# Bias of the experts' up layer as a row of the weights

## What was changed

The last of the 128 input features is dropped: since a normed row sums to zero, its value is minus the sum of the others, so the last feature's weights are subtracted from the other 127 rows of W1, and the row that comes free holds the bias. The input's last feature is set to one in the copy out of PSUM (a scale of 0 and a bias of 1 in the last partition). To have the last feature's weights in 127 partitions, they are loaded with a broadcasting DMA for three experts at a time, and VectorE subtracts them ahead of the centring. The bias matmuls of the up layer, the centring of b1, and b1's part of the bf16 split go.

```diff
--- before.py
+++ after.py
@@ -1605,8 +1605,8 @@
         O, W1, W2 = R["O"], R["W1"], R["W2"]
         room = Room(W2[:, EARLY:NE].rearrange("p e c d -> p (e c d)"))
         W = Routes(room, 2)
-        bf = room.take(FF + EB * D)
-        bsum = room.take(1)
+        bf = room.take(EB * D)
+        WL = [hot.rearrange("p a s -> p (a s)").rearrange("p (e f) -> p e f", f=FF) for hot in W.HOT]
         pS = [ctx.enter_context(nc.psum_tensor(f"s_ps{i}", [P, 2 * CH], F32)) for i in range(RING)]
         acc = [ctx.enter_context(nc.psum_tensor(f"s_acc{i}", [P, CH], F32)) for i in range(2)]
         output_bank = lambda hu: pS[BUFFER["output", hu]][:, 0:CH]
@@ -1614,8 +1614,10 @@
         late_bank = lambda i: pS[BUFFER["late", i]][:, 0:CH]
         scores, exp_done, av_done, v_staged, acc_read, tr_mm, o_done, rec_done = (sem("s_" + n) for n in (
             "scores", "exp_done", "av_done", "v_staged", "acc_read", "tr_mm", "o_done", "rec_done"))
-        v_zero, c_done, w_in, b_in, b_done, one_done, split_done = (sem("s_" + n) for n in (
-            "v_zero", "c_done", "w_in", "b_in", "b_done", "one_done", "split_done"))
+        v_zero, c_done, w_in, b_in, wl_zero, one_done, split_done = (sem("s_" + n) for n in (
+            "v_zero", "c_done", "w_in", "b_in", "wl_zero", "one_done", "split_done"))
+        wl_in, wl_read = [sem(f"s_wl_in{i}") for i in range(2)], sem("s_wl_read")
+        wl_unit = lambda n: (n // 2 + 1) * NQ + 1 + n % 2
         vs, again = sem("s_vec"), sem("s_again")
         exact = ExactMaxima(nc, R, S, Room(*(e[:].rearrange("p a s -> p (a s)") for e in E)), pS, sem, again)
         block = ctx.enter_context(nc.Block())
@@ -1653,12 +1655,21 @@
                 sp.dma_start(W2[:, es].rearrange("p e c d -> p (e c) d"),
                              A["w2"][es].rearrange("e (c p) d -> p (e c) d", p=P)).then_inc(R["w2_in"], 16)
 
+            def w1_last(n):
+                if n >= 2:
+                    sp.wait_ge(wl_read, n - 1)
+                else:
+                    sp.wait_ge(wl_zero, 2)
+                for e in range(3):
+                    sp.dma_start(WL[n % 2][0:P - 1, e, :], A["w1_last"][3 * n + e].partition_broadcast(P - 1)
+                                 ).then_inc(wl_in[n % 2], 16)
+
             exact.sync(sp)
             load(0, 1)
             sp.dma_start(R["wo"][:], A["wo_t"]).then_inc(w_in, 16)
             sp.dma_start(R["bo"][:], A["bo"].partition_broadcast(P)).then_inc(w_in, 16)
             sp.dma_start(R["wg"][:], A["w_gate"]).then_inc(w_in, 16)
-            sp.dma_start(bf, A["b12"]).then_inc(b_in, 16)
+            sp.dma_start(bf, A["b2"]).then_inc(b_in, 16)
             sp.dma_start(R["lnh"][:], A["ln_hid"]).then_inc(R["ln_in"], 16)
             for b in range(B):
                 stored(b)
@@ -1670,6 +1681,9 @@
                     w1(slice(6 * n - 9, 6 * n - 6))
                 if n in (6, 7):
                     w2(slice(3 * n - 18, 3 * n - 15))
+                for i in range(NE // 3):
+                    if n == wl_unit(i):
+                        w1_last(i)
                 if n % NQ == NQ - 1 and n >= 2 * NQ - 1:
                     token_rows(sp, R, n // NQ - 1)
             sp.wait_ge(split_done, 6)
@@ -1716,7 +1730,10 @@
                 pool.wait_ge(one_done, q + 1)
                 nc.gpsimd.affine_select(out=I3[:], in_=I3[:], compare_op=ALU.not_equal, fill=1.0, base=-32 * q,
                                         pattern=[[-1, NE]], channel_multiplier=1).then_inc(one_done, 1)
-            pool.wait_ge(b_done, 1)
+            for i in range(2):
+                nc.gpsimd.memset(WL[i], 0.0).then_inc(wl_zero, 1)
+            nc.gpsimd.tensor_scalar(R["c_keep"], R["ident"][:, P - 1:P], -1.0, 1.0, ALU.mult, ALU.add).then_inc(one_done, 1)
+            pool.wait_ge(b_in, 16)
             nc.gpsimd.tensor_copy(BS[:], bf).then_inc(split_done, 1)
             pool.wait_ge(split_done, 1)
             nc.gpsimd.tensor_tensor(bf, bf, BS[:], ALU.subtract).then_inc(split_done, 1)
@@ -1728,7 +1745,7 @@
             pool.wait_ge(split_done, 5)
             nc.gpsimd.tensor_copy(BS[64:P, :], bf[64:P, :]).then_inc(split_done, 1)
             pool.wait_ge(split_done, 6)
-            pool.wait_ge(one_done, 4)
+            pool.wait_ge(one_done, 5)
             pool.wait_ge(c_done, 4)
 
             pool.wait_ge(R["ln_in"], 16)
@@ -1807,9 +1824,14 @@
                         chain.read(p, 2)
                         chain.read(p, 3)
                     if 1 <= k <= 4 and 1 <= hu <= 2:
-                        e = 6 * (k - 1) + 3 * (hu - 1)
+                        n = 2 * (k - 1) + hu - 1
+                        e = 3 * n
                         if e == 0:
                             v.wait_ge(R["w_in"], 16 * 8)
+                        v.wait_ge(wl_in[n % 2], 48 * (n // 2 + 1))
+                        nc.vector.tensor_tensor(W1[:, e:e + 3, :], W1[:, e:e + 3, :], WL[n % 2], ALU.subtract
+                                                ).then_inc(wl_read, 1)
+                        v.wait_ge(wl_read, n + 1)
                         c.mark(centre(W1[:, e:e + 3, :], wsum[:, e:e + 3]))
                     if (k, hu) == (5, 0):
                         choice.gates()
@@ -1821,8 +1843,6 @@
             stage(0)
             stage(1)
             v.wait_ge(w_in, 48)
-            v.wait_ge(b_in, 16)
-            centre(bf[:, 0:FF].unsqueeze(1), bsum).then_inc(b_done, 1)
             for k in range(HB):
                 half(k)
 
@@ -2174,11 +2194,8 @@
                         pe.wait_ge(hs_done, m - 1)
                     experts = range(n % NB * EB, (n % NB + 1) * EB)
                     for q, e in enumerate(experts):
-                        mm(pH[m % 2][32 * q:32 * q + 32, :], XT[n % 2][:, j * P + 32 * q:j * P + 32 * q + 32],
-                           W1[:, e, :], start=True, stop=False)
-                    for q, e in enumerate(experts):
-                        last = mm(pH[m % 2][32 * q:32 * q + 32, :], I3[:, e:e + 1].broadcast_to([P, 32]),
-                                  BS[:, 0:FF], start=False, stop=True)
+                        last = mm(pH[m % 2][32 * q:32 * q + 32, :], XT[n % 2][:, j * P + 32 * q:j * P + 32 * q + 32],
+                                  W1[:, e, :], start=True, stop=True)
                     last.then_inc(h_mm, 1)
 
             def h_transposes(m, c):
@@ -2199,7 +2216,7 @@
                         pe.wait_ge(ys_done, m - 1)
                     else:
                         pe.wait_ge(R["pos_read"], GR - 1 + m)
-                    mm(out[0:ROWS, :], I3[:, eb:eb + 1].broadcast_to([P, ROWS]), BS[:, FF:FF + EB * D],
+                    mm(out[0:ROWS, :], I3[:, eb:eb + 1].broadcast_to([P, ROWS]), BS[:],
                        start=True, stop=False, skip_group_check=True)
                 pe.wait_ge(ht_done, FC * m + c + 1)
                 for e in range(EB):
@@ -2254,7 +2271,8 @@
                 act.wait_ge(xt_mm, n + 1)
                 if n >= 2:
                     act.wait_ge(h_mm, TPB * (n - 1))
-                nc.scalar.copy(XT[n % 2][:], pX[:, 0:TPB * P]).then_inc(xt_done, 1)
+                nc.scalar.activation(XT[n % 2][:], pX[:, 0:TPB * P], ACT.Identity, bias=ident[:, P - 1:P],
+                                     scale=R["c_keep"]).then_inc(xt_done, 1)
 
             def hidden(n):
                 if n + 1 < NU:
@@ -2519,7 +2537,7 @@
         consts = sb("consts", [P, 8])
         R = {
             "X": sb("x_res", [P, T, D]), "ident": sb("ident", [P, P]), "ones": sb("ones", [P, P]),
-            "c_eps": consts[:, 0:1], "c_eps2": consts[:, 1:2], "c_ln_eps": consts[:, 2:3],
+            "c_eps": consts[:, 0:1], "c_eps2": consts[:, 1:2], "c_ln_eps": consts[:, 2:3], "c_keep": consts[:, 3:4],
         }
         flag = sb("flag", [1, 8], I32)
         R["flag"] = flag[0:1, 0:1]
@@ -2556,7 +2574,7 @@
         R["IDX"], R["G128"], R["G96"] = sb("rows_of", [P, GR, 2, NT], I32), sb("gate_of", [P, GR, NT]), sb("gate_96", [P, GR, NE])
         R["take"], R["lnh"] = sb("take", [P, T, 2], I32), sb("ln_hid", [P, 2, GR, FC])
         R["XS"] = [sb(f"x_in{i}", [P, TPB, D]) for i in range(NXS)]
-        R["BS"], R["I3"] = sb("bias_split", [P, FF + EB * D], BF16), sb("expert_hot", [P, NE], BF16)
+        R["BS"], R["I3"] = sb("bias_split", [P, EB * D], BF16), sb("expert_hot", [P, NE], BF16)
         R["O"], R["SO"] = sb("l_o", [P, TH, D]), sb("l_so", [P, TH, D])
         R["wo"], R["bo"], R["wg"] = sb("l_wo", [P, P]), sb("l_bo", [P, P]), sb("l_wg", [P, NE])
         R["l_lg"], R["l_st"] = sb("l_lg", [P, TH, NE]), sb("l_st", [P, TH, 6])
@@ -2606,12 +2624,12 @@
     got["wo_t"] = f(a["L1_attn_Wo"].T)
     got["bo"] = f(a["L1_attn_bo"])
     got["w_gate"] = f(a["L1_ffn_Wg"])
-    got["w1"] = f(a["L1_ffn_W1"])
+    got["w1"] = f(np.concatenate([a["L1_ffn_W1"][:, :D - 1], a["L1_ffn_b1"][:, None]], axis=1))
+    got["w1_last"] = f(a["L1_ffn_W1"][:, D - 1])
     got["w2"] = f(a["L1_ffn_W2"])
```

(5 more changed lines are left out.)

## What the kernel has to compute

```python
xg = x.reshape(bsz, H, n, d).transpose(1, 0, 2, 3).reshape(H, S, d)   # x has been layer-normed: its mean is 0

def moe_apply(x, combine, dispatch, W, b):
    disp = jnp.einsum('sec,sd->ecd', dispatch, x)
    h = jnp.einsum('ecd,edf->ecf', disp, W) + b[:, None, :]
    return jnp.einsum('sec,ecf->sf', combine, h)

def per_group(xf, lw, lb):
    combine, dispatch = top2_dispatch(xf, Wg, C)
    h = moe_apply(xf, combine, dispatch, W1, b1)      # d 128 -> 512, the up layer; b1 is not zero
    h = layer_norm(h, lw, lb)
    h = jax.nn.relu(h)
    return moe_apply(h, combine, dispatch, W2, b2)    # 512 -> 128
```

## Baseline

| what | value |
|---|---|
| time, median of 3 runs | 1069.93 us (1068.2 to 1072.45) |
| the profiled execution's own time | 1064.53 us |
| its span in the profile | 1062.8 us |
| TensorE busy, matmuls | 890.3 us (84%) |
| ScalarE busy | 782.6 us (74%) |
| VectorE busy | 569.4 us (54%) |
| GpSimd busy | 358.1 us (34%) |
| chain that ended last, by engine, as the page has it | DMA 10%, POOL 8%, issue 6%, PE 4%, DVE 3%, ACT 0% |
| 350 to 450 us (scores): ScalarE, TensorE, VectorE busy | 99.13, 95.82, 43.72 us of 100 |
| 850 to 900 us (experts): TensorE, GpSimd, ScalarE busy | 45.90, 37.80, 30.44 us of 50 |
| ScalarE's copy of the transposed inputs, 128x384 | 24 of them, median 472 ns |
| VectorE's wait for the biases' load, once | 10.8 us |

### Its profile

How to read it: one execution, slowest core, us unless ns; L and a number is a source line. 1 busy time by engine, 2 the same in 40 slices (tenths; PEclk the granted TensorE clock), 3 DMA queues, 4 the chain that set the end, 5 groups by cost and what they waited for, 6 DMA issues and landing times. The chain is left out here.

```text
span 1062.8 us, 19224 instructions
## 1 busy us (share of the span) xinstructions
PE 890.3 (84%) x6570; PEld 412.2 (39%) x6570; DVE 569.4 (54%) x1953; ACT 782.6 (74%) x1146; POOL 358.1 (34%) x335
## 2 busy tenths in 40 slices
PE   3958996859999999999899999998969899777740
PEld 2755673411122222222222223323347576456740
DVE  7589778961134344544425164333642345577777
ACT  1237765879999999999989999995566664665720
POOL 5413445763000000000000000304586677776753
PEclk9778998979999999999989999998989998898875
DMA  6000001454543111211211121264887865776751
GB/s 178 1 1 1 1 1 27 120 133 127 157 136 96 37 51 45 66 45 29 60 40 52 46 66 33 59 182 128 238 170 183 253 174 118 225 198 188 152 147 55
DMA packets 91324, 106.74 MB, mean 100 GB/s; under 512 B 12957, under 2 KB 63902, under 8 KB 91114
## 3 DMA queue, kind: packets, MB, share of 16 engines
q1 hardware_dynamic: 77512, 77.03, 24.4%
q0 software_dynamic: 12224, 27.80, 12.4%
q10 hardware_dynamic: 1506, 0.89, 0.3%
HBM read 69.10 MB, written 36.57 MB: 99 GB/s over the span
## 5 line engine op out<-in xcount | busy, mean ns | idle before, releaser
L1687 ACT ACTIVATE s_e<-s_ps 128x1024 f32<-128x1024 f32 x512 | 476.8, 1065 | 14.7 <-PE s_ps L1857 14.0
L1870 PE MATMUL s_acc<-s_e,s_v 128*32 128x512 f32 x2048 | 276.2, 612 | 0.7 <-ACT s_e L1687 0.7
L1304 POOL DMA_INDIRECT x_in<-x_tokens,rows_of x72 | 72.4, 1005 | 453.4 <-DVE rows_of L1460 416.0
L1857 PE MATMUL s_ps<-qk 51*128 51x512 bf16 x1024 | 180.8, 389 | 22.7 <-ACT s_e L1687 9.7
L1857 PEld LDWEIGHTS s_ps<-qk 51*128 51x128 bf16 x1024 | 41.2, 93 | 274.1 <-ACT s_e L1687 256.9
L2206 PE MATMUL e_py<-w,qk 128*96 128x128 f32 x768 | 103.5, 283 | 0.0
L2206 PEld LDWEIGHTS e_py<-w,qk 128*96 128x96 f32 x768 | 96.1, 172 | 1.7
L2301 ACT ACTIVATE qk<-e_pn,ln_hid 128x384 f32<-128x384 f32 x96 | 63.4, 666 | 38.4 <-PE e_pn L2191 38.2
L2177 PE MATMUL e_ph<-w,qk 128*32 128x512 f32 x576 | 84.0, 658 | 8.5 <-ACT e_hs L2269 7.8
L1304 POOL DMA_INDIRECT e_ya<-y_rows,take x64 | 66.4, 1038 | 33.0 <-issue 23.8
L1870 PEld LDWEIGHTS s_acc<-s_e,s_v 128*32 128x32 f32 x2048 | 40.4, 108 | 81.3 <-issue 54.7
(11 more groups left out here) (460 smaller groups left out, 1407.1 us busy)
## 6 DMA issues: line engine op xcount, KB each, us to landing
h_rows<-e_hs SPq DMA_DIRECT2D x54, 256.0 KB, 3.4
w<-in_w SPq DMA_DIRECT2D x10, 768.0 KB, 6.1
qk<-parts_k SPq DMA_DIRECT2D x64, 96.0 KB
qk<-parts_k SPq DMA_DIRECT2D x64, 64.0 KB
h_rows<-x_res SPq DMA_DIRECT2D x16, 256.0 KB, 3.9
parts_q<-b_parts SPq DMA_DIRECT2D x16, 192.0 KB, 2.8
parts_k<-b_parts SPq DMA_DIRECT2D x16, 192.0 KB, 2.8
qk<-parts_q SPq DMA_DIRECT2D x64, 48.0 KB
```

What stands on the lines that cost most here:

```text
L1304: nc.gpsimd.indirect_dma_start(dst, None, rows, bass.IndirectOffsetOnAxis(ap=idx, axis=0), compute_op=op).then_inc(R["landed"][k % FLIGHT] ...
L1687: nc.scalar.activation(E[g % 4][:, 2 * pair:2 * pair + 2, :], pS[BUFFER["score", 2 * g + pair]][:].rearrange("p (a s) -> p a s", a=2), ACT ...
L1857: last = nc.tensor.matmul(pS[BUFFER["score", 2 * g + pair]][:, a * CH:(a + 1) * CH], K[c % 2][rows, pair, j * P:(j + 1) * P], Q[c % 2][row ...
L1870: last = nc.tensor.matmul(acc[hu % 2][32 * h:32 * h + 32, :], V4[c % 2][:, j, h, :], E[g % 4][:, h, :], start=j == 0, stop=j == TB - 1)
```

## A guess before measuring

ScalarE's exponentials were taken to pace the scores, TensorE and then GpSimd's gathers the experts. A gain of 5.3 us less about 1 us lost gave 4.3 us off 1069.9, so 1065.6 us, range 1058 to 1072 us.

## Measured

New time over old: 1.1397, so slower.

| | before | after |
|---|---|---|
| time, median of 10 runs | 1067.95 us (1063.14 to 1074.97) | 1217.96 us (1211.95 to 1222.31) |
| ratio, 95% interval | | 1.1397 (1.1362 to 1.1432), slower |
| profiled execution, its span | 1064.53, 1062.8 us | 1213.11, 1211.1 us |
| ScalarE's exponentials run from, to | 233.3, 724.4 us | 234.4, 875.8 us |
| from there to the end | 338.4 us | 335.3 us |

The last two rows already place the loss. The stage of the exponentials (the scores) grew from 491.1 to 641.4 us, and what follows it, with all of the experts' tiles, did not grow. The page's groups for this stage answer to the earlier trace rows. They give count, busy us and mean ns, then the idle time before them and who ended it.

The account below looks back on a forecast made before the run.

Parts of the forecast that it names:

- where the queues are mostly empty: Scores: the broadcast loads, 3 experts by 127 partitions by 2 KB, run in mostly empty queues; no time was put on them.
- Nearly all of it hides: Scores: eight new VectorE subtractions, 1.76 us each, 14 us in all, mostly hide as VectorE is busy under half the stage.
- 0 to 2 us: Scores: the loss put on VectorE's eight new subtractions, for transposes that come late.
- the strongest way to the other side: Scores: late VectorE units stall the buffers 1 us in each of eight units, gathers absorb the gain; 1075 us.
- The experts' gain of 4.3 us: Experts: about nine tiles and nine tiles on TensorE's part of the chain lose their bias matmuls, giving 2.2 + 2.1 us.
- 1 us more for buffers: Experts, behind the first group: GpSimd's gathers and their DMAs don't shrink, but some buffers come free earlier, perhaps 1 us.
- 16 to 18 us of TensorE time: Experts: 72 tiles lose four bias matmuls each, 0.22 us per tile at full speed, 0.43 us at the slow clock.
- 2.2 + 2.1 us: Experts: gains while TensorE is on the chain, until the first group is stored (761 us) and from 791 to 820 us.
- The copy out of PSUM keeps its size: Copy of the inputs out of PSUM: claimed to take as long as before, so no time was put on it.
- The wait of 10.8 us for the biases: Start of the scores: VectorE's 10.8 us wait for the biases was claimed to be off the path.

## Review

### Why the prediction was wrong

The forecast was 1065.6 us, a gain of 4.3 us, in a range of 1058 to 1072 us, with a chance of 0.08 for any time more than 0.5% slower. The measured time was 1217.96 us, 14.0% slower. Nearly all of that comes from one step, the loads that bring the last feature's weights to 127 partitions.

**The broadcast loads were taken to be free, and they are the main cause.** The prediction put them aside by size and place: 3 experts by 127 partitions by 2 KB, "where the queues are mostly empty". The queues were nearly empty (a DMA share of 0.18 from 350 to 450 us before), but a load to 127 partitions used only one of the 16 DMA engines: while nothing else loaded, the DMA share was 0.07, where one engine of sixteen is 0.0625, and the rate 25 GB/s. So the loads of one unit needed 31 us where a unit of the scores (one of 32) needs 14.9 us of ScalarE. The keys and queries of the next unit stood behind them in the same queue: SyncE was held for 12.2 to 12.6 us in six issues that take 2.2 us otherwise, TensorE waited for the keys up to 20.8 us at a time, and ScalarE's idle time in the scores rose from 14.7 to 161.5 us. Three runs show it:

- The kernel before with nothing added but these loads took 1212.95 us in one run, 144 us more.
- The change with the loads made to 128 partitions instead of 127 took 1076.81 us, 141 us less, though these loads then move 0.8% more bytes.
- With each load split into 122 and 5 partitions it took 1087.15 us in one run, at twice the DMA share (0.14) and 48 GB/s.

The last two also rule out that reading one 2 KB row over and over was slow, since the source was the same in all of them. The Trainium skill, DMA: Bandwidth & Descriptors, in the section on why a DMA increments its semaphore by 16, says that the number of engines is the largest up to 16 that divides the slowest dimension of both sides, and names 127 partitions as a case of one engine. These traces agree at 127 partitions (share 0.07) and at 122 (0.14, near the 0.125 of two engines).

**"Nearly all of it hides" was wrong for VectorE, and 0 to 2 us was mis-sized.** The prediction argued from VectorE's mean busy share, under half, and put 0 to 2 us on transposes that come late. The eight subtractions took 1.75 us each, as forecast, but in four of the eight places VectorE's copy of the attention's accumulator out of PSUM, which TensorE transposes next, had followed the centring pass of the weights without a gap, so there the added pass made the copy late. In the other four VectorE had been idle for 3.0 to 5.2 us ahead of it, and the pass fitted in. With the loads to 128 partitions, cutting the subtraction to one column brought the ratio to before from 1.0081 to 0.9998, which is 8.9 us, uncertain by about 4 us. The traces show 6.3 us in the scores (497.3 against 491.0 us), where TensorE waited 6.3 us in four places for the late copy. Whether there is anything beyond these 6.3 us was not settled. The prediction named this stall as the strongest way to the other side, with 1 us in each of eight units, and left it out of the sum. Its 1075 us is near the 1076.81 us measured with the loads to 128 partitions, but partly by luck: the stall came to about 1.6 us in four units, and 8 us on top of 1069.9 with all of the gain absorbed is 1078, not 1075.

**The experts' gain of 4.3 us, and 1 us more for buffers, did not arrive.** The prediction split the 16 to 18 us of TensorE time that the bias matmuls of the up layer take, which the change drops, into a small part on the path and a large part off it. That was right in kind: the kernel before without these matmuls took 1067.46 us, a ratio of 0.9992 (0.9965 to 1.0018), so the gain was 3.7 us at most, and 16 us is ruled out. But the small part was not won either. It was put at 2.2 + 2.1 us (the rows of the chain add up to 2.4 us for each of the two stretches of nine tiles). In the first stretch three tiles gained 0.7 us (5.00 against 5.68 us). TensorE then waited 2.3 us for VectorE's late chain instead of 0.9, the granted clock was then at its lower level (0.50, 1.2 GHz) for 1.7 us, and the next three tiles took 3.69 us where three at full speed take 2.91. So the first gather of partners came 37.3 us after the last exponential, against 37.4 us before, at a mean clock of 0.86 against 0.91. In the second stretch the chain ran through GpSimd's gathers until 816 us, with three of the nine tiles on it. Three other kernels without these matmuls show that the first stretch can be won: at clocks of 0.95 to 1.00 the first gather came after 33.6 to 34.5 us. But from there to the end their executions took 301.7 to 307.6 us, against 301.0 us before, so the gathers behind it gave nothing back. Each of these is one execution. TensorE waited 2.2 to 2.4 us for VectorE in all of them, so that wait alone does not decide whether the clock falls, and what does was not settled.

**"The copy out of PSUM keeps its size" was wrong**, without effect on the time that could be seen. As an activation with a scale and a bias read from SBUF it took 668 ns instead of the 472 ns of a plain copy, 24 times. The Trainium skill, ScalarE: Activation LUTs, section ACT is a hardware spline evaluator, under What ACT_TABLE_LOAD costs, says that each such per-partition operand adds about 93 ns. Two of them make an estimate of 186 ns, near the 196 ns measured.

**What held.** The wait of 10.8 us for the biases at the start of the scores was off the path: with it gone, the change with loads to 128 partitions and the subtraction cut to one column had 491.0 us of scores, against 491.1 us before, and a time of 0.9998 of before.

### What to carry to other kernels

Count the engines of a DMA before its bytes: dropping one partition, 128 to 127, turned loads that cost 1.3 us in the whole kernel into 31 us of one engine per unit, and everything behind them in the queue waited. If a row isn't wanted, load it anyway and leave it out of the arithmetic. And ask for slack at the place in an engine's program where the new instruction stands: a mean busy share under half did not keep passes of 1.75 us off the path in four places of eight.

### What the runs showed that was not expected

- The queue pushes back on its issuer. Three loads on one engine held SyncE for 13.5 to 21.8 us in the issuing instructions, and in all eight units with such loads the six issues of queries behind them took 12.2 to 12.6 us instead of 2.2. With the same loads to 128 partitions three issues took 2.57 us at the first of these units.
- Loads of 2 KB rows moved 25 GB/s at a DMA share of 0.07 (127 partitions) and 48 GB/s at 0.14 (122 and 5 partitions).
- Taking 288 matmuls from TensorE lowered its busy time in the whole kernel by 12.6 us (890.3 to 877.7), not by the 30.9 us that their row showed, and the time did not move measurably.
- Without the bias matmuls, the stretch from the last exponential to the first gather of partners took 37.3 to 37.4 us in three executions at a mean granted clock of 0.86, and 33.6 to 34.5 us in three others at 0.95 to 1.00.
